# A decoder layer on eight cores: the MLP's norm applied behind its products, the last down unit stacked, and every engine's calls in a new order

## The chip, the cores and the metric

The kernel runs on all 8 cores of one Trainium2 chip. Each core computes 256 of the 2048 tokens (4 of the 32 sequences of 64 tokens) and holds all weights itself; nothing is exchanged. The time is the device time of the slowest core in microseconds (us). Engines: PE multiplies matrices, ACT applies functions and scaled copies, DVE and POOL work element by element, SP issues the DMAs.

## The reference, cut to what matters

```python
# layer 0
mp = memory @ W_mem.T                              # projected memory, 128 -> 256
ctx = softmax(x @ mp.T / 16) @ mp
fused = x + sigmoid(concat(x, ctx) @ W_gate.T + b_gate) * ctx
x = rmsnorm(fused) * norm_w
# layer 1; vm chooses between two sets of weights ("v" and "l") for each token
mixed = where(vm, n(x) @ v_qkv, n(x) @ l_qkv)      # n: rms norm times a weight row
h = x + where(vm, att @ v_dense, att @ l_dense)    # att: causal, 16 heads of 16, rotary q and k
h = h + cctx @ cdense_w                            # cross attention, 16 heads of 8
mi = ln_post_attn_w * (h * rsqrt(mean(h*h) + 1e-6))
out = h + where(vm, silu(mi @ v_gate) * (mi @ v_up) @ v_down,
                    silu(mi @ l_gate) * (mi @ l_up) @ l_down)   # inner width 688
```

## The kernel before

A core's 256 tokens are two tiles of 128 (`t` = 0, 1); in most steps the tokens lie on the 128 rows. Every engine's program is one written list of calls without loops, and an engine works through its list strictly in order, so a call whose wait isn't met holds all that stand behind it on that engine. The order of these lists is what sets the order of the work. Semaphores connect the lists.

Large products are made in three pieces to keep float32 accuracy: an operand is split into a high part (rounded to the fp32r type) and a low part (the rest), and high by high, high by low and low by high are added up in PSUM. The large weights come in 15 chunks (0 to 3 qkv, 4 dense, 5 to 10 gate and up, 11 to 13 down, 14 the last down rows) through a ring of five staging buffers, `stage`: SP loads chunk n into buffer n mod 5 (`load_chunk`), ACT or DVE makes its high part (`split_chunk`, `split_hi`), and DVE or POOL its low part (`split_lo`), after which the buffer may be loaded anew.

The stages of one tile, with the engine of each step: layer 0's softmax and gate; `fused_t` on PE (turned, and masked for the two weight sets by `diag`), `split_ft` on ACT and DVE; `qkv_high`, `qkv_low`, `qkv_values` on PE; `values_out` and `fill_vblk` on ACT; `rotary` on DVE; `keys_t`, `queries_t`, `scores` on PE with `k_out` (DVE) and `q_out` (ACT) between them. Attention `k` (0 self, 1 cross), by halves `c` of the heads: `highest` (DVE), `less_top` (PE), `probs` (the exponential, ACT), `probs_t` (PE), `probs_t_out` (ACT), `values` (PE), `context` (DVE). Then `context_t` (PE), `ctx_t_out` (ACT), `dense` (PE), `add_dense` (DVE); for cross attention `cross_input_t`, `cross_q`, `cross_scores`; `cross_context_t`, `cross_dense` (PE) and `add_cross` (DVE).

The MLP: `x3_weigh` (DVE) multiplies by the weight row into `f`; `squares_x3` (ACT) and `root(3, t)` (POOL) give the norm `rms[:, 3]`; `mi_high` (ACT, L456 on) and `mi_low` (DVE, L744 on) multiply by the norm and split; `mlp_input_t` (PE) turns both parts, `mi_high_out` and `mi_low_out` bring them back. `gate_up(t, j)` makes the gate and up columns of part `j` (256, 256 and 176 wide), `tanh_part` and `mlp` turn them into the inner values `h`, `turn_h` turns these, `split_h` and `h_low` split them, and `down(t)` multiplies by the down weights. 688 is five blocks of 128 and 48 left over: the sixth unit of `down` has 64 rows. For t = 0 it is three products of 64 rows by 512 columns (both weight sets side by side in one bank); for t = 1 `left_units` makes six of 64 rows by 256 columns, the two sets on different halves of the array. `turn_h` writes the last 64 inner columns onto both row halves, and the host puts the last 48 down rows into both halves of `w_down_left`. `warm_*` calls and `first_warm` are products of zeros that nothing reads.

Of the kernel before, what the change touches and what calls it, by code (L numbers as in the profile page):

```python
# [49 lines left out]
def build_program(nc, a, out):  # L50
    with ExitStack() as ctx:
# [12 lines left out]
        down_hi, down_lo = sb("down_hi", [P, UNITS, E * D], F32R), sb("down_lo", [P, UNITS, E * D], F32R)  # L64
# [60 lines left out]
        both, minus_half = sb("both", [P, NT]), sb("minus_half", [P, 1])  # L125
        idle = sb("idle", [P, 2 * P], F32R)
# [67 lines left out]
        chunks.append((a["w_down_left"], P, E * D, down_hi[:, FULL], down_lo[:, FULL]))  # L194
# [31 lines left out]
        ck_mm, ck_r, cv_r = sem("ck_mm"), sem("ck_r"), sem("cv_r")  # L226
        idle_set, b_hi_r, b_lo_r = sem("idle_set"), sem("b_hi_r"), sem("b_lo_r")
# [28 lines left out]
        def _(sp):  # L256
# [19 lines left out]
            load_chunk(6)
            load_chunk(8)
            load_chunk(7)
            load_chunk(9)
            load_chunk(10)  # L280
            load_chunk(13)
            load_chunk(11)
            load_chunk(14)
            load_chunk(12)
# [6 lines left out]
        def _(act):  # L291
# [183 lines left out]
            act.preload_act_table(ACT.Exp)  # L475
            q0_out()
            wmt_out()
            c_tok_out(0)
            c_tok_out(1)
            mask_tables()  # L480
            bias_high()
            exp0()
            gm_out()
            p0_t_out()
            split_chunk(1)
            am_out(0)
            diagonals(0)
            trig_out()
            am_out(1)
            gate(0)  # L490
            diagonals(1)
            gate(1)
            split_chunk(2)
            squares_f(0)
            split_ft(0)
            split_ft(1)
            squares_g(0)
            squares_f(1)
            split_chunk(4)
            squares_g(1)  # L500
            trig_scale(0)
            residual(0)
            split_chunk(5)
            values_out(0)
            trig_scale(1)
            fill_vblk(0)
            q_out(0)
            split_chunk(6)
            split_chunk(8)
            values_out(1)  # L510
            q_out(1)
            probs(0, 0, 0)
            probs(0, 0, 1)
            probs_t_out(0, 0, 0)
            residual(1)
            probs_t_out(0, 0, 1)
            fill_vblk(1)
            probs(1, 0, 0)
            probs(1, 0, 1)
            ctx_t_out(0)  # L520
            ck_blocks()
            probs_t_out(1, 0, 0)
            split_chunk(10)
            probs_t_out(1, 0, 1)
            squares_x2(0)
            x2_t_out(0)
            split_chunk(9)
            cq_out(0)
            ctx_t_out(1)
            split_chunk(13)  # L530
            probs(0, 1, 0)
            probs(0, 1, 1)
            probs_t_out(0, 1, 0)
# [944 lines left out]
```

## Time and profile before

| | us |
|---|---|
| median of 3 runs (85.51 to 85.64) | 85.6 |
| the profiled execution | 85.7 |
| its span on the slowest core (core 1) | 83.9 |
| spans of the other cores | 82.7 to 83.8 |
| PE busy | 78.3 (93%) |
| ACT busy | 47.4 (56%) |
| DVE busy | 43.1 (51%) |
| POOL busy | 31.0 (37%) |

The span runs from the first to the last instruction of a core; 1.8 us of the execution's 85.7 lie around it. Busy is the time in which at least one instruction of the engine was under way; the matmuls overlap, so that a PE that starts a product every 0.12 us, each 0.28 us long, is busy throughout. The distance between two starts tells what a product costs there. The granted clock of PE is 1.000 in this execution on seven cores and 0.999 on one.

### The profile page before, as it was taken

Reading aid. Unit: us, or ns where it says so; the run is one execution under the profiler, and the core shown is the slowest. Engines: PE = TensorE matmul, PEld = TensorE weight load, DVE = VectorE, ACT = ScalarE, POOL = GpSimd, SP = SyncE. Lnnn points to the kernel's source line nnn. Section 1 sums busy time; section 2 is a strip of 40 time slices with the busy share of each in tenths; the row PEclk is TensorE's granted clock in tenths of the full one; section 3 lists DMA queues with packets and bytes.
Section 4 is the critical chain, followed back from the end, with each engine's and each line's share of the span. In section 5 each row is a group of like instructions: output and inputs, shape, how many; then the busy total and the mean of one; then the engine's idle time right before and its main releaser. Section 6 shows DMA issues by size and latency. Waiting matters only on the chain.

```text
span 83.9 us, 1632 instructions; the slowest of 8 cores (82.7 to 83.9 us)
## 1 busy us (share of the span) xinstructions
PE 78.3 (93%) x618; PEld 62.9 (75%) x618; DVE 43.1 (51%) x117; ACT 47.4 (56%) x117; POOL 31.0 (37%) x33
## 2 busy tenths in 40 slices
PE   4999999999999999999979979999999999999960
PEld 4977766778979668887558757888898679866850
DVE  1102768799698836384581373806385135402520
ACT  6007846999887797899729779824526303201000
POOL 4600000056999993002894285666104700000000
PEclk9999999999999999999999999999999999999999
DMA  2898999596871392810040001600000000000101
GB/s 21 286 161 263 308 328 331 180 266 203 207 258 47 54 279 40 301 53 0 0 100 33 0 0 10 240 8 0 0 0 0 0 0 0 8 0 0 55 8 63
DMA packets 3321, 8.61 MB, mean 103 GB/s; under 512 B 369, under 2 KB 882, under 8 KB 3314
## 3 DMA queue, kind: packets, MB, share of 16 engines
q1 hardware_dynamic: 3314, 8.52, 34.8%
q8 instruction: 5, 0.08, 0.4%
q14 instruction: 2, 0.02, 0.1%
HBM read 8.25 MB, written 0.26 MB: 101 GB/s over the span
## 4 chain that ended last, share of the span: by engine, by line
PE 87%; DVE 4%; ACT 4%; issue 1%; DVEq 0%
PE ps L919 78%; PE ps L1155 4%; ACT sm L425 2%; DVE top L696 2%; PE ps L1250 1%; PE ps L1199 1%; PE ps L1181 1%; PE ps L1009 1%; DVE inv L704 1%; DVE ctx_n L708 1%; ACT sm L293 1%; DVE y L584 1%; ACT vblk L308 0%; ACT w_l L293 0%; DVE cctx_n L708 0%
## 5 line engine op out<-in xcount | busy, mean ns | idle before, releaser
L848 POOL TENSOR_TENSOR gu_lo<-stage,gu_hi 128x1024 fp32r<-128x1024 f32 (+1 forms) x6 | 12.8, 2143 | 0.8 <-ACT gu_hi L293 0.8
L852 POOL TENSOR_TENSOR rms<-mean_sq,minus_half 128x1 f32<-128x1 f32 x6 | 3.8, 639 | 20.2 <-ACT kblk L308 9.9
L848 POOL TENSOR_TENSOR down_lo<-stage,down_hi 128x512 fp32r<-128x512 f32 (+1 forms) x4 | 7.3, 1831 | 7.4 <-ACT down_hi L293 7.4
L919 PE MATMUL ps<-gu_hi,t_hi 128*128 128x512 f32 (+1 forms) x24 | 9.5, 396 | 0.0
L919 PE MATMUL ps<-gu_lo,t_hi 128*128 128x512 f32 (+1 forms) x24 | 8.9, 372 | 0.0
L919 PE MATMUL ps<-idle 128*128 128x256 f32 x31 | 7.4, 377 | 1.2 <-DVE idle L587 1.2
L468 ACT ACTIVATE h<-ps 128x256 f32<-128x256 f32 (+1 forms) x6 | 2.2, 362 | 9.5 <-PE ps L919 9.5
L919 PEld LDWEIGHTS ps<-idle 128*128 128x128 f32 x31 | 5.7, 256 | 2.1 <-DVE idle L587 1.2
L581 DVE TENSOR_TENSOR h_lo<-ps,h_hi 128x256 fp32r<-128x256 f32 x6 | 2.5, 422 | 6.7 <-ACT h_hi L293 6.7
L919 PE MATMUL ps<-gu_hi,t_lo 128*128 128x512 f32 (+1 forms) x24 | 6.0, 371 | 0.0
L919 PE MATMUL ps<-down_hi,h_hi 128*128 128x256 f32 (+3 forms) x18 | 6.0, 352 | 0.0
L696 DVE TENSOR_REDUCE top<-ps 128x8 fp32r<-128x512 f32 x8 | 5.1, 685 | 1.5 <-PE ps L919 1.5
L1155 PE MATMUL ps<-ident,sm 128*128 128x128 f32 x32 | 5.1, 281 | 0.8 <-ACT sm L425 0.6
L293 ACT ACTIVATE gu_hi<-stage 128x1024 fp32r<-128x1024 f32 (+1 forms) x6 | 5.8, 974 | 0.0
L919 PE MATMUL ps<-qkv_hi,t_hi 128*128 128x512 f32 (+1 forms) x16 | 5.6, 352 | 0.0
L919 PE MATMUL ps<-down_hi,h_lo 128*128 128x256 f32 (+3 forms) x18 | 5.5, 318 | 0.0
L919 PE MATMUL ps<-down_lo,h_hi 128*128 128x256 f32 (+3 forms) x18 | 5.4, 318 | 0.0
L919 PE MATMUL ps<-qkv_lo,t_hi 128*128 128x512 f32 (+1 forms) x16 | 5.4, 339 | 0.0
L919 PEld LDWEIGHTS ps<-gu_hi,t_hi 128*128 128x128 f32 x24 | 4.5, 188 | 0.9 <-issue 0.2
L293 ACT ACTIVATE sm<-ps 128x512 f32<-128x512 f32 x8 | 4.7, 601 | 0.8 <-PE ps L1155 0.6
L293 ACT ACTIVATE h_hi<-ps 128x256 fp32r<-128x256 f32 x6 | 2.3, 381 | 4.8 <-PE ps L919 4.7
L919 PEld LDWEIGHTS ps<-gu_lo,t_hi 128*128 128x128 f32 x24 | 4.5, 188 | 0.6
(180 smaller groups left out, 186.7 us busy)
## 6 DMA issues: line engine op xcount, KB each, us to landing
stage<-in_w_gu SPq DMA_DIRECT2D x4, 512.0 KB, 6.3
stage<-in_w_qkv SPq DMA_DIRECT2D x4, 384.0 KB, 8.1
stage<-in_w_down SPq DMA_DIRECT2D x2, 512.0 KB, 4.6
stage<-in_w_gu SPq DMA_DIRECT2D x2, 352.0 KB, 4.5
stage<-in_w_dense SPq DMA_DIRECT2D x1, 512.0 KB, 9.3
w_late<-in_w_late SPq DMA_DIRECT2D x1, 512.0 KB, 9.7
xw<-in_xw SPq DMA_DIRECT2D x1, 384.0 KB, 3.9
gxf<-in_gxf SPq DMA_DIRECT2D x1, 313.0 KB, 6.1
```

The costliest lines, as they stand in the source:

```text
L293: return act.activation(out_, in_, ACT.Copy, scale=scale)
L425: act.activation(sm[:, t, c, :].rearrange("p (j n) -> p j n", j=2), half_banks(t, c), ACT.Exp, scale=float(HD) ** -0.5 if k == 0 else rms[ ...
L468: act.activation(h_part(t, j), ps[:, part_bank(t, j), 0:PARTS[j]], ACT.Tanh, scale=0.5).then_inc(th_r, 1)
L581: return dve.tensor_tensor(out_, full, f32(hi_part), ALU.subtract)
L584: return dve.scalar_tensor_tensor(out=out_, in0=in0, scalar=factor, in1=in1, op0=ALU.mult, op1=ALU.add)
L696: dve.tensor_reduce(top[:, t, c, :].rearrange("p (j g) -> p j g", j=2), half_banks(t, c).rearrange("p j (g s) -> p j g s", s=S), AX_X, ALU ...
L704: dve.reciprocal(inv[:, t, :, :], pv[:, :, 2 * width:block_]).then_inc(inv_r[k], 1)
L708: last = dve.tensor_tensor(to[:, :, e, :], pv[:, :, e * width:(e + 1) * width], inv[:, t, :, e:e + 1].to_broadcast([P, PAIRS, width]), ALU ...
L848: pool.tensor_tensor(lo, stage[0:rows, n % RING, 0:cols], f32(hi), ALU.subtract).then_inc(w_lo_r[n % RING], 1)
L852: pool.tensor_tensor(rms[:, n, t:t + 1], mean_sq[:, n, t:t + 1], minus_half[:, :], ALU.pow).then_inc(rms_r[n], 1)
L919: return pe.matmul(o, lhs, rhs, start=start, stop=stop, skip_group_check=True)
L1155: last = pe.transpose(ps[:, SC(t, c), i * P:(i + 1) * P], sm[:, t, c, i * P:(i + 1) * P], ident[:, :])
```

## The change

Four things are done.

1. `mi_high` and `mi_low` no longer multiply by the norm and `mi_high` doesn't wait for it. POOL's new `mlp_factors(t)` makes `norm_half` (half the norm), by which `tanh_part` scales, and `out_factor` (half the pick of the weight set times the norm squared), by which `result` scales.
2. The last down unit's high and low weights stand stacked on the rows: rows 0 to 63 of `down_hi[:, FULL]` hold the high part and rows 64 to 127 the low part (`split_left_lo` on DVE, in place of POOL's `split_lo(14)`). `h`'s last columns stand on both row halves already, so that one product of 128 rows makes two of the three pieces.
3. `down(1)` makes the left unit by set, in two banks, one behind the other.
4. The calls of SP, ACT, DVE, POOL and PE are listed in another order. There are 14 leading products of zeros (15 before), then 5 (4 before); six `warm_gate` as before, one of them now inside the qkv products; three more pairs stand elsewhere.

```diff
@@ ACT
             def mi_high(t):
                 act.wait_ge(mi_r, t + 1)
-                act.wait_ge(rms_r[3], t + 1)
-                copy(mi_hi[:, t, :], f[:, t, 0:D], rms[:, 3, t:t + 1]).then_inc(mi_hi_r, 1)
+                copy(mi_hi[:, t, :], f[:, t, 0:D]).then_inc(mi_hi_r, 1)
...
             def tanh_part(t, j):
                 act.wait_ge(gu_mm, part_count(t, j))
-                act.activation(h_part(t, j), ps[:, part_bank(t, j), 0:PARTS[j]], ACT.Tanh, scale=0.5).then_inc(th_r, 1)
+                act.wait_ge(norm_half_r, t + 1)
+                act.activation(h_part(t, j), ps[:, part_bank(t, j), 0:PARTS[j]], ACT.Tanh, scale=norm_half[:, t:t + 1]
+                               ).then_inc(th_r, 1)
@@ DVE
+            def split_left_lo():
+                n, upper = LEFT_CHUNK, slice(HALF, P)
+                _, _, cols, hi, _ = chunks[n]
+                dve.wait_ge(w_hi_r[n % RING], turn(n))
+                lo_part(hi[upper], stage[upper, n % RING, 0:cols], hi[upper]).then_inc(w_lo_r[n % RING], 1)
...
             def mi_low(t):
                 dve.wait_ge(mi_hi_r, t + 1)
-                dve.scalar_tensor_tensor(out=mi_lo[:, t, :], in0=f[:, t, 0:D], scalar=rms[:, 3, t:t + 1],
-                                         in1=f32(mi_hi[:, t, :]), op0=ALU.mult, op1=ALU.subtract).then_inc(mi_lo_r, 1)
+                lo_part(mi_lo[:, t, :], f[:, t, 0:D], mi_hi[:, t, :]).then_inc(mi_lo_r, 1)
@@ POOL
+            def mlp_factors(t):
+                pool.wait_ge(rms_r[3], t + 1)
+                pool.tensor_scalar(norm_half[:, t:t + 1], rms[:, 3, t:t + 1], 0.5, None, ALU.mult).then_inc(norm_half_r, 1)
+                pool.wait_ge(half_r, 1)
+                pool.tensor_scalar(out_factor[:, :, t], pick_half[:, :, t], rms[:, 3, t:t + 1], rms[:, 3, t:t + 1],
+                                   ALU.mult, ALU.mult).then_inc(out_factor_r, 1)
@@ PE, down(t)
-                def left_units():
-                    terms = [(h_hi, down_hi), (h_hi, down_lo), (h_lo, down_hi)]
...
+                def left_unit(bank, cols, first, stop):
+                    w = down_hi[:, FULL, cols]
+                    o = ps[:, bank, 0:cols.stop - cols.start]
+                    mm(o, h_hi[:, FULL, tile(t)], w, first, False)
+                    return mm(o, h_lo[:, FULL, tile(t)], w, False, stop)
                 if t == 0:
-                    units(H(t), slice(0, E * D), range(UNITS), 0, FULL).then_inc(down_mm, 1)
+                    units(H(t), slice(0, E * D), range(FULL), 0, None)
+                    pe.wait_ge(w_lo_r[LEFT_CHUNK % RING], turn(LEFT_CHUNK))
+                    left_unit(H(t), slice(0, E * D), False, True).then_inc(down_mm, 1)
                 else:
                     units(H(t), slice(0, D), range(FULL), 0, None)
-                    left_units().then_inc(down_mm, 1)
+                    pe.wait_ge(h_lo_r, part_count(t, len(PARTS) - 1))
+                    left_unit(H(t), slice(0, D), False, True).then_inc(down_mm, 1)
+                    left_unit(G(t), slice(D, E * D), True, False)
                     units(G(t), slice(D, E * D), range(FULL), None, FULL - 1).then_inc(down_mm, 1)
@@ PE, the list of calls: two lines of many
             mlp_input_t(0)
-            warm_norm()
-            warm_norm()
-            cross_context_t(1)
+            cross_dense(1)
             gate_up(0, 0)
-            cross_dense(1)
+            mlp_input_t(1)
```

On ACT, around the first exponentials of self attention (`sm<-ps` in `probs`; `v_tok` is `values_out`, `res` is `residual`, `vblk` is `fill_vblk`, `trig_s` is `trig_scale`, `gu_hi` and `dense_hi` are weight splits, `q_t` is `q_out`), before:

```order
30 L293 ACTIVATE v_tok<-ps,rms 128x256
31 L293 ACTIVATE trig_s<-trig,rms 128x32
32 L293 ACTIVATE vblk<-v_tok 64x8x16 x4
33 L293 ACTIVATE q_t<-ps 128x256
34 L293 ACTIVATE gu_hi<-stage 128x1024 x2
35 L293 ACTIVATE v_tok<-ps,rms 128x256
36 L293 ACTIVATE q_t<-ps 128x256
37 L425 ACTIVATE sm<-ps 128x512 x2
```

and with the change, the same stretch of ACT's list:

```order
24 L296 ACTIVATE v_tok<-ps,rms 128x256
25 L296 ACTIVATE res<-res,rms 128x256
26 L296 ACTIVATE vblk<-v_tok 64x8x16 x4
27 L296 ACTIVATE trig_s<-trig,rms 128x32
28 L296 ACTIVATE gu_hi<-stage 128x1024
29 L296 ACTIVATE q_t<-ps 128x256
30 L296 ACTIVATE dense_hi<-stage 128x1024
31 L296 ACTIVATE v_tok<-ps,rms 128x256
32 L296 ACTIVATE vblk<-v_tok 64x8x16 x4
33 L296 ACTIVATE q_t<-ps 128x256
34 L296 ACTIVATE gu_hi<-stage 128x1024
35 L428 ACTIVATE sm<-ps 128x512 x2
```

The first tile's `residual`, the second tile's `fill_vblk` and one weight split more now stand between the first `values_out` and the first `probs`.

On PE, where the MLP begins (`sm` turned is `probs_t`, `cvblk,sm` are `values` of cross attention, `cctx_n` turned is `cross_context_t`, `diag,mi_*` is `mlp_input_t`, `w_late,cctx_t` is `cross_dense`, `gu_*` is `gate_up`), before:

```order
116 L1155 MATMUL ps<-ident,sm 128x128 x8
117 L919 MATMUL ps<-idle 128x256
118 L919 MATMUL ps<-cvblk,sm 64x18 x16
119 L919 MATMUL ps<-diag,mi_hi 128x256 x2
120 L919 MATMUL ps<-diag,mi_lo 128x256 x2
121 L919 MATMUL ps<-idle 128x256 x2
122 L1211 MATMUL ps<-ident,cctx_n 128x128
123 L919 MATMUL ps<-gu_hi,t_hi 128x512
```

and with the change:

```order
120 L939 MATMUL ps<-w_late,cctx_t 128x256
121 L939 MATMUL ps<-cvblk,sm 64x18 x16
122 L939 MATMUL ps<-idle 128x256 x2
123 L1231 MATMUL ps<-ident,cctx_n 128x128
124 L939 MATMUL ps<-diag,mi_hi 128x256 x2
125 L939 MATMUL ps<-diag,mi_lo 128x256 x2
126 L939 MATMUL ps<-w_late,cctx_t 128x256
127 L939 MATMUL ps<-gu_hi,t_hi 128x512
```

The second tile's `cross_context_t` has moved ahead of the first tile's `mlp_input_t`, and its `cross_dense`, which stood behind the first `gate_up`, ahead of it. The second tile's `mlp_input_t` now follows the first `gate_up` directly; it stood behind the second one.

On PE in `down(1)`, the left unit between the first bank and the second, before:

```order
218 L919 MATMUL ps<-down_hi,h_hi 128x256
219 L919 MATMUL ps<-down_lo,h_hi 128x256
220 L919 MATMUL ps<-down_hi,h_lo 128x256
221 L919 MATMUL ps<-down_hi,h_hi 128x256 x2
222 L919 MATMUL ps<-down_lo,h_hi 128x256 x2
223 L919 MATMUL ps<-down_hi,h_lo 128x256 x2
```

and with the change:

```order
218 L939 MATMUL ps<-down_hi,h_hi 128x256
219 L939 MATMUL ps<-down_lo,h_hi 128x256
220 L939 MATMUL ps<-down_hi,h_lo 128x256
221 L939 MATMUL ps<-down_hi,h_hi 128x256
222 L939 MATMUL ps<-down_hi,h_lo 128x256
223 L939 MATMUL ps<-down_hi,h_hi 128x256
224 L939 MATMUL ps<-down_hi,h_lo 128x256
```

Six products on half the rows have become four on all rows.

## Rows read from the trace of the kernel before

**Rows 1.** The page: engines on the chain that ended last, shares of the span.

```profile
PE 87%; DVE 4%; ACT 4%; issue 1%; DVEq 0%
```

**Rows 2.** The chain of waits: start us, us, what.

```profile
43.43 0.69 ACT sm L425
...
81.27 0.48 DVE y L584
```

**Rows 3.** Timeline of PE, the left units: start us, us, engine, line, what.

```profile
74.76 0.40 PE L919 MATMUL ps<-down_hi,h_lo 128*128 128x512 f32 x1
...
75.99 0.33 PE L1250 MATMUL ps<-ident,h 128*128 128x128 f32 x1
...
78.38 0.28 PE L919 MATMUL ps<-down_hi,h_lo 128*128 128x256 f32 x1
78.59 0.38 PE L919 MATMUL ps<-down_hi,h_hi 64*128 64x256 f32 x2
...
79.14 0.39 PE L919 MATMUL ps<-down_hi,h_hi 128*128 128x256 f32 x1
79.36 0.28 PE L919 MATMUL ps<-down_lo,h_hi 128*128 128x256 f32 x1
79.48 0.28 PE L919 MATMUL ps<-down_hi,h_lo 128*128 128x256 f32 x1
```

**Rows 4.** Timeline of PE: the first `dense`, and the MLP's first products.

```profile
35.83 0.47 PE L919 MATMUL ps<-dense_hi,ctx_hi 128*128 128x512 f32 x1
...
53.84 0.51 PE L919 MATMUL ps<-gu_hi,t_hi 128*128 128x512 f32 x1
...
56.76 0.59 PE L919 MATMUL ps<-w_late,cctx_t 128*128 128x256 f32 x2
...
57.42 0.40 PE L919 MATMUL ps<-gu_lo,t_hi 128*128 128x512 f32 x1
57.66 0.40 PE L919 MATMUL ps<-gu_hi,t_hi 128*128 128x512 f32 x1
```

**Rows 5.** Timeline of ACT from the first `values_out`; in brackets idle before.

```profile
23.28 0.47 ACT L293 ACTIVATE v_tok<-ps,rms 128x256 f32<-128x256 f32 x1 [0.61 <-PE ps L919]
...
23.87 1.27 ACT L293 ACTIVATE vblk<-v_tok 64x128 f32<-64x128 f32 x4
25.60 0.39 ACT L293 ACTIVATE q_t<-ps 128x256 f32<-128x256 f32 x1 [0.46 <-PE ps L1115]
26.01 2.01 ACT L293 ACTIVATE gu_hi<-stage 128x1024 fp32r<-128x1024 f32 x2
...
29.40 1.20 ACT L425 ACTIVATE sm<-ps 128x512 f32<-128x512 f32 x2 [0.24 <-PE ps L919]
...
41.00 0.38 ACT L293 ACTIVATE ctx_hi<-ps 128x256 fp32r<-128x256 f32 x1 [0.28 <-PE ps L1181]
```

**Rows 6.** Timeline of ACT, cross attention's last probabilities to the MLP's input.

```profile
49.31 1.34 ACT L425 ACTIVATE sm<-ps,rms 128x512 f32<-128x512 f32 x2 [0.54 <-PE ps L919]
...
50.95 1.07 ACT L293 ACTIVATE sm<-ps 128x512 f32<-128x512 f32 x2
51.91 0.51 ACT L293 ACTIVATE mi_hi<-f,rms 128x256 fp32r<-128x256 f32 x1
```

**Rows 7.** Timeline of POOL and DVE beside it: weight split, norm, `x3_weigh` twice.

```profile
48.54 2.35 POOL L848 TENSOR_TENSOR gu_lo<-stage,gu_hi 128x1024 fp32r<-128x1024 f32 x1 [0.39 <-ACT gu_hi L293]
50.20 0.97 DVE L738 TENSOR_TENSOR f<-res,w_late 128x256 f32<-128x256 f32 x1
51.12 0.55 POOL L852 TENSOR_TENSOR rms<-mean_sq,minus_half 128x1 f32<-128x1 f32 x1 [0.23 <-ACT vblk L308]
...
57.85 0.43 DVE L738 TENSOR_TENSOR f<-res,w_late 128x256 f32<-128x256 f32 x1
```

**Rows 8.** The page: DMA issues, KB each, us from issue to landing.

```profile
stage<-in_w_gu SPq DMA_DIRECT2D x2, 352.0 KB, 4.5
stage<-in_w_dense SPq DMA_DIRECT2D x1, 512.0 KB, 9.3
```

More of the change, by code:

```diff
@@ L125, in build_program @@
         both, minus_half = sb("both", [P, NT]), sb("minus_half", [P, 1])
+        norm_half, out_factor = sb("norm_half", [P, NT]), sb("out_factor", [P, E, NT])
         idle = sb("idle", [P, 2 * P], F32R)
@@ L475, in _ @@
             act.preload_act_table(ACT.Exp)
+            wmt_out()
             q0_out()
-            wmt_out()
+            mask_tables()
             c_tok_out(0)
-            c_tok_out(1)
-            mask_tables()
             bias_high()
@@ L483, in _ @@
             gm_out()
+            c_tok_out(1)
             p0_t_out()
-            split_chunk(1)
[L486 to L492, printed above, removed]
+            am_out(0)
+            am_out(1)
+            diagonals(0)
+            diagonals(1)
+            gate(0)
+            gate(1)
+            split_chunk(1)
             split_chunk(2)
-            squares_f(0)
             split_ft(0)
             split_ft(1)
+            squares_f(0)
+            trig_out()
             squares_g(0)
             squares_f(1)
-            split_chunk(4)
[L500 to L509, printed above, removed]
+            trig_scale(0)
+            squares_g(1)
+            values_out(0)
+            residual(0)
+            fill_vblk(0)
+            trig_scale(1)
+            split_chunk(5)
+            q_out(0)
+            split_chunk(4)
             values_out(1)
+            fill_vblk(1)
             q_out(1)
+            split_chunk(7)
             probs(0, 0, 0)
@@ L788, in _ @@
             fuse(1)
+            split_lo(1)
+            split_hi(3)
             split_lo(2)
-            split_hi(3)
+            split_lo(3)
             weigh(0)
+            split_ft(0)
             weigh(1)
-            split_lo(3)
-            split_ft(0)
             split_ft(1)
@@ L798, in _ @@
             k_out(0)
+            ones_in_blocks()
             rotary(1, 1)
@@ L896, in _ @@
             root_both(0)
-            root(0, 1)
-            cross_q_weights()
             root_both(1)
             split_lo(5)
+            cross_q_weights()
+            root(0, 1)
             split_lo(4)
+            split_lo(7)
+            split_lo(9)
+            root(2, 0)
+            root(2, 1)
+            split_lo(10)
             split_lo(6)
+            root(3, 0)
+            mlp_factors(0)
             split_lo(8)
-            root(2, 0)
-            split_lo(9)
-            split_lo(10)
+            root(3, 1)
+            mlp_factors(1)
             split_lo(13)
-            root(2, 1)
-            split_lo(7)
-            root(3, 0)
-            split_lo(14)
+            split_lo(12)
             split_lo(11)
-            root(3, 1)
-            split_lo(12)
         @block.tensor
@@ L1379, in _ @@
-            warm_norm()
-            cross_context_t(1)
+            cross_dense(1)
             gate_up(0, 0)
-            cross_dense(1)
+            mlp_input_t(1)
             gate_up(0, 1)
+            gate_up(0, 2)
+            gate_up(1, 0)
             turn_h(0, 0)
-            mlp_input_t(1)
-            gate_up(0, 2)
+            gate_up(1, 1)
             turn_h(0, 1)
-            gate_up(1, 0)
             turn_h(0, 2)
-            gate_up(1, 1)
             turn_h(1, 0)
             gate_up(1, 2)
+            down(0)
@@ L1393, in _ @@
             turn_h(1, 1)
-            down(0)
             turn_h(1, 2)
```

193 lines of the change are left out of this document (95 added, 98 removed).

## The prediction

> **What bounds the kernel now.** I read the page first: 87% of the chain that ended last is PE's [rows 1], so what counts is PE's own work plus the moments in which PE waits for an exponential, a maximum or a copy. The chain of waits then shows where: up to 53.84 it leaves PE again and again, as at 43.43 for ACT's exponential [rows 2]; from `gate_up(0, 0)` at 53.84 [rows 4] it never leaves PE until DVE's last `y` at 81.27 [rows 2]. So there are two regimes. Behind 53.84 PE is closed: a product taken out there shortens the kernel by its distance to the next start. Ahead of it, PE's work is partly free, and the order decides how early `gate_up(0, 0)` can begin. The sum is made against the profiled execution, 85.7, of which 1.8 lie around the span of 83.9; the median of the runs is 85.6, so what I say in differences holds for both within 0.1.
>
> **The left unit.** For t = 0, three half-height products of 512 columns: the last full one starts at 74.76 and the next thing at 75.99 [rows 3]. A 512-column product costs 57.66 - 57.42 = 0.24 in a closed row [rows 4], so the unit took 75.99 - 74.76 - 0.24 = 0.99. That is 0.27 more than three such products; I read the rest as the change to half height and back. Now two full-height products: 0.48. Saved 0.51. For t = 1, six products of 256 columns in pairs: 79.14 - 78.38 - 0.12 = 0.64, with 0.12 for one such product (79.48 - 79.36) [rows 3]. Now four, 0.48. Saved 0.16. Together 0.7. All of it lies in the closed part. The bounds: if the switch of height isn't saved, 0.7 - 2 x 0.27 = 0.15; above, 0.7, since the products themselves are priced by rows of the same width. The low part moves from POOL to DVE, where it has over 10 us until `down(0)`.
>
> **`cross_dense(1)`.** It stood inside the closed part: from 56.76 to the product behind the next one, 57.42, less one product: 0.66 - 0.24 = 0.42 [rows 4]. It goes ahead of `gate_up(0, 0)`, beside `mi_high_out(0)`, for which PE waits there anyway (the copy takes about as long, 0.5 to 0.6 as the 512-column copies in [rows 6]). So 0.4 leaves the closed part; what it costs ahead is in the next sum.
>
> **The norm edit by itself: nothing.** In the first tile POOL's root ran from 51.12 to 51.67, while ACT made two copies until 51.91 and took `mi_high` at once [rows 6, 7]. The wait on the norm ended inside work that ACT does first anyway. In the second tile it ends early against a closed PE. The new waits: `tanh_part` waits for `norm_half`, made from a root that is done some 5 us before; behind it on ACT stand only tanh and splits of the same stage. `result` waits for `out_factor`, due some 25 us later. `mlp_factors` is four small POOL operations, bounded from above by the root's 0.55 each [rows 7], ahead of `split_lo(8)`, which `gate_up(0, 1)` needs over 2 us after it is made. If that cover went, each 0.1 on POOL would be 0.1 on PE. Bounds 0 and +1.1, taken 0.
>
> **The order up to the first `gate_up`.** I follow the new lists by hand with durations of the old trace, and the reader gets the landmarks.
> - Front: `scores0` no longer stands behind products that wait for `gxf`, but `exp0` now stands behind `mask_tables` and `c_tok_out(0)` on ACT. I get 0.2 to 0.3 earlier at the gate, and lose it again on DVE, where three weight splits and `weigh(0)` now precede the first `split_ft`. The first `values_out` comes at 23.2, as before (23.28 [rows 5]).
> - ACT from there to the first `probs`: before, 6.1 us (23.28 to 29.40), with idle times of 0.46 and 0.24 that the rows show and a like one of 0.4, so 5.0 of work [rows 5]. Now `residual(0)` (0.4 by its width, that of `v_tok`, 0.47 long with overlap), a second `fill_vblk` (1.27) and a third split (1.0) stand there too: 5.0 + 2.7 = 7.7, somewhat less as they run back to back; I take 7.5. The first `probs` at 30.7, **1.3 later** than 29.40.
> - From there both tiles' halves alternate on ACT (`probs` 0.6 each, copies 0.54 each [rows 5, 6]): four and four with one `residual`, 5.0. Before, the second tile's stood behind waits and splits. `dense(0)` starts at 36.4 instead of 35.83 [rows 4], but the second tile has caught up: its `ctx_t_out`, behind three splits, comes at 38.9 instead of 41.00 [rows 5].
> - Cross attention: the first exponential at 43.5 instead of 43.43 [rows 2], since `ck_blocks` (four copies) has moved in front of `cq_out(0)`. The second tile's scores are made before the first tile's probabilities are turned, and its exponentials come at 47.0 instead of 49.31 [rows 6].
> - `mi_high(0)` at 50.5 instead of 51.91 [rows 6]. But `cross_context_t(1)` now stands ahead of `mlp_input_t(0)` on PE and waits for DVE's `context(1, 1)`, until 51.4. Then both parts of `mlp_input_t(0)`, `cross_dense(1)`, and `gate_up(0, 0)` at **52.8 instead of 53.84** [rows 4]: 1.0 earlier. A walk of some sixty steps, each good to 0.05: I give it 0.5 to 1.6.
>
> **The sum.** 0.7 + 0.4 + 1.0 = 2.1; a few turns of `h` now stand together, for which I take nothing. 85.7 - 2.1 = 83.6, with 83.0 to 84.1 for this case (1.6 and 0.5 in place of 1.0).
>
> **A rule weighed.** `x3_weigh(0)` took 0.97 where POOL's split (48.54 to 50.89) was under way, and 0.43 in the second tile, where none was [rows 7]: 0.5 of waiting. In the new order POOL splits nothing at 50.1, so I count 0.43 there; with 0.97, `mi_high(0)` would come at 51.0, still before 51.4, and the sum stays. But `split_lo(8)` (2.35 long) now runs from about 51.8 to 54.2, over the second tile's `x3_weigh` and near `mi_low`.
> The Trainium skill (SBUF — State Buffer, on the port that VectorE and GpSimd share) says that a VectorE instruction with two SBUF inputs and a GpSimd one that reads SBUF exclude each other for the whole instruction, the first to start having its way. By that rule, the trace agrees, and rival B below is its doing.
>
> **The rivals.**
> - A. Only the two edits in the closed part pay; the 1.3 that ACT loses before the first `probs` eats what the second tile gains, and `gate_up(0, 0)` stays at 53.8. For it: that slip is the surest number of my walk, all first-tile landmarks up to cross attention are late or level. Against: PE waits at 53.8 for the end of a chain through the second tile, too, and that one is 2 us earlier. 85.7 - 1.1 = 84.6.
> - B. `mlp_input_t(1)` comes too early for its data. It now starts 2.9 after `gate_up(0, 0)`, at 55.7, rather than behind the second `gate_up`. Its chain from `cross_dense(1)` at 52.7: `add_cross` and `x3_weigh` (0.9), blocked until split_lo(8) ends at 54.2, then 0.4, `mi_high` 0.5, `mi_low` 0.5: 55.6. It just fits; if POOL is 0.5 to 1 later, PE stands as long. Then 84.4.
> - C. Slower: a weight chunk is late. On ACT `split_chunk(9)` now stands ahead of `ctx_t_out(1)`. Its load waits for the low part of chunk 4, on POOL behind chunk 5's low part, the query weights and a root, at 32.5 by my walk. The two 352 KB loads took 4.5, the 512 KB of chunk 4 took 9.3 when others were under way [rows 8]. So it lands between 37.0 and 41.8, and ACT is there at 37.1. Each us later is 1 us on the kernel: it eats the gain from a landing of 6.7 us on, and at 9.3 the time is 88.3. Middle of these, 87.0. For it: ACT is in order and four stages stand behind. Against: only two or three loads are under way then.
>
> **The numbers.** Forecast (83.6) 0.60, A 0.19, B 0.07, C 0.09, and 0.05 for a gain beyond 1.6 in the order. The range of 8 in 10 is 82.8 to 85.2: it takes in A and B, and leaves out C and the far end. A change of 0.2% (0.17 us) is about what a measurement can tell. Faster: the forecast, A, B and the far end, less a little for A turning to nothing: 0.87. Within 0.2%: 0.04. Slower: 0.09.
>
> **What would show it.** In the new profile: two full-height products of 512 columns and four of 256 in `down`, no change of height there, 0.24 and 0.12 apart; the first exponential near 30.7; the second tile's `ctx_t_out` near 38.9; no idle time on ACT before `split_chunk(9)`; the cross exponentials of the second tile near 47; `gate_up(0, 0)` near 52.8 and from there to the last `y` 26.3 without a wait, where it was 27.4. The forecast is wrong if `gate_up(0, 0)` starts later than 53.4, if PE waits behind it at `mlp_input_t(1)`, or if the closed part is not a good 1.1 shorter.

## The result, and the profile after

The changed kernel takes 85.09 us (median of five runs, 84.85 to 85.26), the kernel before in runs beside it 85.64 (85.51 to 85.64). The ratio is 0.9924, with a 95% interval of 0.9898 to 0.995: 0.55 us faster, where 2.1 had been worked out. The time lies in the range given, but near its end, where the range had been drawn to take in rival A's 84.6. Only a quarter of the forecast gain came. In the profiled execution the time is 85.09 too, 83.3 of it the span. A few executions of any of these kernels, the kernel before too, run slower than the rest (up to 95.1 us), and the ratios leave them out.

The page of the changed kernel: engines on the chain that ended last, shares of the span (before: [rows 1]).

```profile
PE 71%; ACT 11%; DVE 6%; DMA 5%; issue 3%; DVEq 0%
```

PE has lost 16 points of the chain, ACT and DVE have gained 9, and 5 are a load at the start. What changed where the MLP begins is told by three timelines of the changed kernel, slowest core (7): start us, us, engine, line, what, in brackets idle before. First PE, at the first `dense` and around the first `gate_up` (with [rows 4] of before):

```profile
36.79 0.47 PE L939 MATMUL ps<-dense_hi,ctx_hi 128*128 128x512 f32 x1
...
52.46 0.33 PE L1231 MATMUL ps<-ident,cctx_n 128*128 128x128 f32 x1 [0.32 <-DVE cctx_n L719]
...
53.16 0.70 PE L939 MATMUL ps<-w_late,cctx_t 128*128 128x256 f32 x2
53.72 0.50 PE L939 MATMUL ps<-gu_hi,t_hi 128*128 128x512 f32 x1
...
56.45 1.20 PE L939 MATMUL ps<-gu_hi,t_lo 128*128 128x512 f32 x4 [0.61 <-DVE t_lo L761]
57.49 0.40 PE L939 MATMUL ps<-diag,mi_hi 128*128 128x256 f32 x2
```

`gate_up(0, 0)` starts at 53.72 (53.84 before), `cross_dense(1)` stands ahead of it as it should, and 2 us into it PE waits for `t_lo`, a wait that the kernel before doesn't have. DVE and POOL at that place, and the last `y` (81.27 before, [rows 2]):

```profile
54.35 1.44 DVE L749 TENSOR_TENSOR f<-res,w_late 128x256 f32<-128x256 f32 x1
55.72 0.68 DVE L761 CAST t_lo<-ps 128x512 fp32r<-128x512 f32 x1
...
51.75 0.55 POOL L863 TENSOR_TENSOR rms<-mean_sq,minus_half 128x1 f32<-128x1 f32 x1 [3.68 <-ACT vblk L311]
52.40 0.44 POOL L869 TENSOR_SCALAR norm_half<-rms 128x1 f32<-128x1 f32 x1
...
53.13 2.39 POOL L859 TENSOR_TENSOR gu_lo<-stage,gu_hi 128x1024 fp32r<-128x1024 f32 x1
...
80.68 0.48 DVE L595 SCALAR_TENSOR_TENSOR y<-ps,out_factor,res 128x256 f32<-128x256 f32 x1 [1.51 <-PE ps L939]
```

`x3_weigh(1)` (`f<-res,w_late`) takes 1.44 instead of 0.43 ([rows 7] has both lengths, with and without a split beside it), because POOL's `split_lo(8)` runs from 53.13 to 55.52. And `mi_low_out(0)` (`t_lo<-ps`), which now stands behind it in DVE's list, starts at 55.72. POOL had stood idle for 3.68 before its root, though the high part it splits from had been ready since 43.1, where ACT's split ended.

The norm edit may have a share in this, which no run separates. Its first two operations on POOL, `mlp_factors(0)`, take the time from 52.40 to 53.13. Without them `split_lo(8)` would have begun at about 52.40 and ended 0.7 earlier, at about 54.8; `x3_weigh(1)` would have ended 0.27 behind that, as here, and `t_lo` would have been ready near 55.7, just when PE asks for it. This is an estimate from these rows.

ACT around the first exponentials, same core (before: [rows 5]):

```profile
23.13 0.48 ACT L296 ACTIVATE v_tok<-ps,rms 128x256 f32<-128x256 f32 x1 [0.77 <-PE ps L939]
...
29.37 0.38 ACT L296 ACTIVATE q_t<-ps 128x256 f32<-128x256 f32 x1
...
30.74 1.24 ACT L428 ACTIVATE sm<-ps 128x512 f32<-128x512 f32 x2
...
36.55 2.41 ACT L296 ACTIVATE gu_hi<-stage 128x704 fp32r<-128x704 f32 x3
38.91 0.38 ACT L296 ACTIVATE ctx_hi<-ps 128x256 fp32r<-128x256 f32 x1
...
44.21 0.69 ACT L428 ACTIVATE sm<-ps,rms 128x512 f32<-128x512 f32 x1 [0.44 <-PE ps L939]
...
51.63 0.42 ACT L296 ACTIVATE mi_hi<-f 128x256 fp32r<-128x256 f32 x1
```

**Two distances.** Absolute starts of different cores don't compare: each core's span begins at its own first instruction, and the first `values_out` stands at 21.69 on core 4 of the changed kernel and at 23.13 on core 7. From there on the cores of the kernel before agree within 0.06, and so do those of the changed kernel. So I measure two distances: the *front*, from the first `values_out` to `gate_up(0, 0)`, and the *closed part*, from there to the last `y`.

| | front | closed part | both |
|---|---|---|---|
| before | 30.56 | 27.43 | 57.99 |
| changed | 30.59 | 26.96 | 57.55 |

The front has gained nothing (the 0.12 between 53.84 and 53.72 is the cores' different beginning), the closed part 0.47, of 1.1 expected.

### The profile page after: what moved, and what is told of

Read it like the earlier page. It is cut to its first block, busy times and chain, and to the rows that moved or that the text cites. A ratio compares the mean times of both kernels' runs of the same rounds, so it can differ in the third digit from the quotient of the medians.

```text
span 83.3 us, 1634 instructions; the slowest of 8 cores (81.8 to 83.3 us)
## 1 busy us (share of the span) xinstructions
PE 76.2 (92%) x615; PEld 62.0 (74%) x615; DVE 43.7 (52%) x118; ACT 48.4 (58%) x117; POOL 31.2 (37%) x36
## 4 chain that ended last, share of the span: by engine, by line
PE 71%; ACT 11%; DVE 6%; DMA 5%; issue 3%; DVEq 0%
PE ps L939 61%; PE ps L1175 6%; DMA xw<-in_xw 5%; ACT vblk L296 3%; ACT ckblk L296 2%; DVE f L749 2%; PE ps L1270 1%; PE ps L1029 1%; DVE res L595 1%; ACT dense_hi L296 1%; ACT v_tok L296 1%; ACT q_t L296 1%; DVE top L707 1%; ACT sm L428 1%; DVE t_lo L761 1%
## 5 line engine op out<-in xcount | busy, mean ns | idle before, releaser
L859 POOL TENSOR_TENSOR down_lo<-stage,down_hi 128x1024 fp32r<-128x1024 f32 (+1 forms) x3 | 6.1, 2034 | 4.0 <-ACT down_hi L296 4.0
L471 ACT ACTIVATE h<-ps,norm_half 128x256 f32<-128x256 f32 (+1 forms) x6 | 2.7, 452 | 7.4 <-PE ps L939 7.4
L939 PE MATMUL ps<-down_hi,h_hi 128*128 128x256 f32 (+1 forms) x18 | 5.8, 324 | 0.0
L939 PE MATMUL ps<-down_hi,h_lo 128*128 128x256 f32 (+1 forms) x18 | 5.7, 319 | 0.0
L939 PEld LDWEIGHTS ps<-gu_hi,t_lo 128*128 128x128 f32 x24 | 4.3, 188 | 1.7 <-DVE t_lo L761 1.0
L939 PE MATMUL ps<-down_lo,h_hi 128*128 128x256 f32 (+1 forms) x15 | 4.8, 318 | 0.0
```

The costliest lines, as they stand in the source:

```text
L859: pool.tensor_tensor(lo, stage[0:rows, n % RING, 0:cols], f32(hi), ALU.subtract).then_inc(w_lo_r[n % RING], 1)
L939: return pe.matmul(o, lhs, rhs, start=start, stop=stop, skip_group_check=True)
```

## The experiments

All compute the full result. Ratios are to the kernel before, run beside each of them. Differences between experiments are read from the two distances (core that the page shows unless said otherwise), since the three groups of runs were made on different chips.

| kernel | median us | ratio (95%) | front | closed |
|---|---|---|---|---|
| changed | 85.09 | 0.9924 (0.9898 to 0.995) | 30.59 | 26.96 |
| e1 left unit alone | 85.68 | 0.9986 (0.9958 to 1.0015) | 30.51 | 27.29 |
| e2 norm edit alone | 85.69 | 0.999 (0.9957 to 1.0023) | 30.54 | 27.41 |
| e3 low copy first | 84.38 | 0.9822 (0.9786 to 0.9859) | 30.60 | 26.11 |
| e4 POOL's split first | 84.15 | 0.9785 (0.9748 to 0.9821) | 30.60 | 26.10 |
| e5 left unit, later split | 85.05 | 0.9927 (0.9896 to 0.9957) | 30.53 | 26.60 |
| e6 norm edit undone | 88.59 | 1.0322 (1.0296 to 1.0348) | 32.93 | 28.51 |
| e7 two splits moved | 84.28 | 0.9828 (0.9799 to 0.9858) | 30.59 | 26.09 |
| e8 order alone | 89.23 | 1.0386 (1.0352 to 1.0421) | 32.92 | 29.33 |
| e9 query first | 84.8 | 0.9883 (0.9858 to 0.9908) | 31.16 | 26.09 |
| e10 e3, e4, e7, e9 together | 83.83 | 0.9766 (0.9743 to 0.9789) | 30.22 | 26.10 |
| e11 order, POOL's split first | 86.2 | 1.0029 (1.0001 to 1.0056) | 31.02 | 26.99 |
| e12 e4, norm edit undone | 85.49 | 0.9946 (0.9916 to 0.9976) | 31.02 | 26.13 |

For e11 and e12 the distances are those of core 3 and core 5, at full clock.

### The wait in `gate_up(0, 0)`: e3 and e4

Two ways to take the same wait away, both on the changed kernel. e3, on DVE:

```diff
+            mi_low_out(0)
             add_cross(1)
             x3_weigh(1)
-            mi_low_out(0)
```

> The changed kernel with DVE's mi_low_out(0) ahead of add_cross(1) and x3_weigh(1), where it stood before the change. Theory: in the changed kernel PE waits in gate_up(0, 0) from 55.7 to 56.45 for t_lo, which DVE makes only after x3_weigh(1) (1.44 us there, 0.43 alone); here t_lo is ready at 53.9, the wait goes, 0.7 us less: 84.4. x3_weigh(1) is still blocked by POOL's split_lo(8) until 55.5, and mlp_input_t(1) is due at 56.5, so it just fits. Rival (my forecast's rival B): the blocked x3_weigh(1) then holds up mlp_input_t(1) instead, and the gain is 0.2 us or less.

e4, on POOL:

```diff
+            split_lo(8)
             root(3, 0)
             mlp_factors(0)
-            split_lo(8)
```

> The changed kernel with POOL's split_lo(8) ahead of root(3, 0), in POOL's idle time from 48.1 to 51.7. Theory: x3_weigh(1) is no longer blocked, takes 0.43 again and mi_low_out(0), though still behind it, is done by 55.5, just before PE asks for it at 55.7: 0.7 us less, 84.4. Rival: x3_weigh(1) is slow for a cause other than POOL's split (DVE behind ACT or PE on the same data); then it stays at 1.4 and the time at 85.1. If instead split_lo(8) blocks something else earlier (context(0, 1) has one SBUF input and should not care), the time rises.

e3 came to 84.38, e4 to 84.15; 84.4 was expected of both. Timelines of DVE and PE in e3 (core 6):

```profile
53.41 0.69 DVE L761 CAST t_lo<-ps 128x512 fp32r<-128x512 f32 x1 [0.60 <-PE ps L939]
...
54.47 1.40 DVE L749 TENSOR_TENSOR f<-res,w_late 128x256 f32<-128x256 f32 x1
...
53.80 0.50 PE L939 MATMUL ps<-gu_hi,t_hi 128*128 128x512 f32 x1
...
55.77 1.10 PE L939 MATMUL ps<-gu_hi,t_lo 128*128 128x512 f32 x4
```

and in e4 (core 5):

```profile
48.04 2.37 POOL L859 TENSOR_TENSOR gu_lo<-stage,gu_hi 128x1024 fp32r<-128x1024 f32 x1
...
54.36 0.43 DVE L749 TENSOR_TENSOR f<-res,w_late 128x256 f32<-128x256 f32 x1
54.71 0.68 DVE L761 CAST t_lo<-ps 128x512 fp32r<-128x512 f32 x1
...
53.73 0.51 PE L939 MATMUL ps<-gu_hi,t_hi 128*128 128x512 f32 x1
...
55.71 1.09 PE L939 MATMUL ps<-gu_hi,t_lo 128*128 128x512 f32 x4
```

In e3 `x3_weigh(1)` is blocked as in the changed kernel (1.40) and nothing waits for it any longer; in e4 it isn't blocked (0.43) and the low copy behind it is in time. Either way the low products start 1.97 or 1.98 behind the first one instead of 2.73, and the closed part falls from 26.96 to 26.1. So the wait needs both: the block of 1.0 and the place in DVE's list. It costs 0.86, which is 0.75 at the low products and 0.11 because products just behind a wait are a little further apart (56.45 to 57.49 is 1.04, 55.71 to 56.64 in e4 is 0.93).

The Trainium skill (SBUF — State Buffer, "SBUF: two separate sides") has the rule for this: of a VectorE instruction with two SBUF inputs and a GpSimd one that reads SBUF, the one that starts first holds the shared port for its whole instruction, and the other waits. The three kernels agree with it in what blocks: with a split under way `x3_weigh(1)` took 1.44 and 1.40 and ended 0.27 and 0.28 behind the split's recorded end; with none it took 0.43. They agree less well in the length: behind a full block all of its 0.43 would follow, an estimate that is 0.15 above what was measured, and the measured lengths decide.

### The left unit: e1 and e5

Both are the kernel before with the stacked left unit alone; they differ in where DVE makes its low part. e1:

```diff
             mi_low_out(1)
+            split_left_lo()
             mlp(0, 1)
```

> The kernel before with only the last down unit stacked (its low part made by DVE's split_left_lo behind mi_low_out(1), POOL's split_lo(14) left out). Theory as predicted: the closed part loses 0.51 us in down(0) and 0.16 in down(1), together 0.7: ratio 0.992 (85.6 to 84.9), and the stretch from gate_up(0, 0) to the last y 27.4 becomes 26.7. Rival 1: a full-height product costs nothing less than the half-height ones plus their switch, 0.1 to 0.2 us: ratio 0.998 to 0.999. If this rival holds, the missing gain of the change lies in the left unit.

e5:

```diff
             h_low(0, 2)
+            split_left_lo()
             mlp(1, 0)
```

> The kernel before with the last down unit stacked, as in the first experiment, but with DVE's split_left_lo behind h_low(0, 2) instead of ahead of mlp(0, 1). Theory: the unit itself is worth 0.7 us, and the first experiment lost 0.6 of it because split_left_lo (0.69 us on DVE) held up mlp(0, 1), and that turn_h(0, 1) on PE; here DVE stands idle at that place, so 84.9, ratio 0.992. Rival: DVE's stop in the first experiment cost nothing and the closed part is held elsewhere; then 0.998 again.

e1 is no faster. The chain of waits in e1 shows why (start us, us, what):

```profile
61.58 0.69 DVE down_hi L589
...
62.30 0.43 DVE h L765
...
63.23 0.44 PE ps L1258 x2
```

PE waits there for `h` of part 1, and the split (`down_hi L589`, 0.69) stands ahead of it on DVE: 0.69 of the unit's gain is given back (27.29 against e5's 26.60). The 0.7 that was expected of e1 missed by that; its rival has the number but not the reason. Moved behind that work, e5 has a closed part of 26.60, 0.83 shorter than before. The unit as timed on PE in e5 (core 4), t = 0 and the middle of t = 1 (before: [rows 3]; e5 was expected at ratio 0.992 and has 0.9927):

```profile
74.97 0.40 PE L927 MATMUL ps<-down_hi,h_hi 128*128 128x512 f32 x1
...
75.44 0.27 PE L1258 MATMUL ps<-ident,h 128*128 128x128 f32 x1
...
77.91 0.28 PE L927 MATMUL ps<-down_hi,h_hi 128*128 128x256 f32 x1
...
78.38 0.28 PE L927 MATMUL ps<-down_hi,h_hi 128*128 128x256 f32 x1
78.50 0.28 PE L927 MATMUL ps<-down_lo,h_hi 128*128 128x256 f32 x1
```

75.44 - 74.97 = 0.47 and 78.38 - 77.91 = 0.47, as forecast (0.48 each): the change of height is saved. The 0.83 lies above the upper bound of 0.7, and the rows place the rest behind the unit, where the prediction had stopped counting. Before, the product that follows the return to full height comes 79.36 - 79.14 = 0.22 later ([rows 3]); in e5 the same two are 78.50 - 78.38 = 0.12 apart. At t = 0 the turn of `h` behind the unit is followed by the next at a distance of 0.26 before and 0.20 in e5. The unit is worth the same in the new order: e11 and e12 differ in it alone, 26.99 - 26.13 = 0.86.

### The norm edit: e2, e6, e12

e2 is the kernel before with the norm edit alone (`mlp_factors(t)` behind `root(3, t)` on POOL):

```diff
             root(3, 0)
+            mlp_factors(0)
...
             root(3, 1)
+            mlp_factors(1)
```

> The kernel before with only the norm edit (mi_high and mi_low without the norm, mlp_factors(t) behind root(3, t) on POOL). Theory: nothing, within 0.2%, since the root ended inside copies that ACT makes first; gate_up(0, 0) starts at 53.8 as before. Rival: mi_high and mi_low are shorter (a plain copy 0.42 for 0.51, a subtraction 0.42 for 0.48) and stand on the path into gate_up(0, 0): up to 0.2 us faster.

It changes nothing, as forecast. e6 is the changed kernel with the norm put back, `mlp_factors` left out and `tanh_part` and `result` as before; the part that matters here:

```diff
             def mi_high(t):
                 act.wait_ge(mi_r, t + 1)
-                copy(mi_hi[:, t, :], f[:, t, 0:D]).then_inc(mi_hi_r, 1)
+                act.wait_ge(rms_r[3], t + 1)
+                copy(mi_hi[:, t, :], f[:, t, 0:D], rms[:, 3, t:t + 1]).then_inc(mi_hi_r, 1)
```

> The changed kernel with the norm edit undone (mi_high waits for the norm and multiplies by it, no mlp_factors), order and stacked unit kept. Theory: in the new order the norm edit is worth something, since mi_high(0) starts at 51.63 right behind squares_x3(0) and the root ends only at 52.3: mi_high(0) 0.7 later, mi_low(0) to 53.3, gate_up(0, 0) 0.4 to 0.5 later, and the second tile's root stands behind split_lo(8) too: 85.5 to 85.8. Rival, the prediction's sentence (the norm edit by itself nothing): 85.1, unchanged.

It is 3.5 us slower than the changed kernel, a clear miss. Timelines in e6 of PE, DVE and POOL (core 5):

```profile
52.54 0.50 PE L928 MATMUL ps<-diag,mi_hi 128*128 128x256 f32 x2 [0.17 <-ACT mi_hi L295]
54.54 0.80 PE L928 MATMUL ps<-diag,mi_lo 128*128 128x256 f32 x2 [1.50 <-DVE mi_lo L755]
...
56.42 0.63 PE L928 MATMUL ps<-gu_lo,t_hi 128*128 128x512 f32 x1
56.84 0.63 PE L928 MATMUL ps<-gu_hi,t_hi 128*128 128x512 f32 x1
...
52.52 1.97 DVE L755 SCALAR_TENSOR_TENSOR mi_lo<-f,rms,mi_hi 128x256 fp32r<-128x256 f32 x1 [0.53 <-ACT mi_hi L295]
...
51.85 2.35 POOL L858 TENSOR_TENSOR gu_lo<-stage,gu_hi 128x1024 fp32r<-128x1024 f32 x1
```

`mi_high(0)` now waits for the root, `mi_low(0)` comes after `split_lo(8)` has begun and is blocked until it has ended (1.97 instead of 0.48), and PE stands for 1.50. Then products of 512 columns follow 0.42 apart, not 0.235, and the granted clock is 0.50: the lower level of 1.2 GHz. The granted clock and PE's busy time in two stretches, core 5 and then core 2 of the same execution (us, us, PE busy with its count, PEclk, DMA share, GB/s):

```profile
54.00:56.00 2.00, 1.46 (x5) 0.50 0.31 78
56.00:58.00 2.00, 2.00 (x6) 0.50 0.91 293
...
54.00:56.00 2.00, 2.00 (x11) 1.00 0.80 236
56.00:58.00 2.00, 2.00 (x12) 1.00 0.39 158
```

Core 2 had the same wait (1.50) and kept its clock: 58.64 from the first `values_out` to the last `y`, where core 5 took 61.44. So the waits cost 58.64 - 56.70 = 1.9 against e4, which has neither root wait nor block, and the fall of the clock 2.8 more on core 5. On the other six cores that fell it cost 1.4 to 2.7. The fall comes inside the wait and not behind it: on core 0, whose wait ends at 53.66, the mean from 52.00 to 54.00 is 0.61 already. The slowest of eight cores sets the time.

e12 is e4 with the norm put back, so without the block.

> The changed kernel with the norm edit undone, as in the sixth experiment (88.6), and POOL's split_lo(8) ahead of root(3, 0). Against the fourth experiment (84.15) this is the worth of the norm edit where nothing blocks. Theory: mi_high(0) waits for the root, some 0.4 us, and is longer by 0.1, of which cross_context_t(1) on PE hides a part: 84.3 to 84.6, clock 1.00. Rival: the norm's wait alone is enough to open a gap in which the clock falls: above 86.

85.49 against e4's 84.15. `mi_low(0)` takes 0.48 there; the front is 0.42 longer than e4's (31.02 to 30.60), which is the wait for the root and the longer copy and subtraction, and most cores show only that. But core 3 of the profiled execution, the slowest, fell to the low level (the second row is a stretch as above):

```profile
51.75 0.51 PE L928 MATMUL ps<-diag,mi_hi 128*128 128x256 f32 x2 [0.17 <-ACT mi_hi L295]
...
54.00:56.00 2.00, 2.00 (x7) 0.50 0.00 0
```

Products are 0.42 to 0.43 apart from 53.82 to 55.95, 58.71 for both parts together where core 5 has 57.15. Its longest wait in the 8 us before is 0.32, for DVE's `cctx_n`, the same as in e4; what e12 has more is the one of 0.17 for `mi_hi` and the distance of 0.52 between the two halves of `mlp_input_t` (51.75 to 52.27), 0.32 in e4. Runs lie between 84.75 and 85.94. In 9 of the 12 one core's mean clock is down to 0.98, in the other three (84.75, 84.88, 85.0) none. The norm's wait isn't the only thing that brings this on: one of e4's six runs (86.64) has a core at 0.98 too. But it makes it common: without that wait it is that one run of 31 (changed kernel, e3, e4, e7, e9, e10). The edit that is worth nothing in the old order is worth 0.4 on each core in the new one, and 1.3 in the time; the expectation (84.3 to 84.6) had the 0.4 and not the clock, its rival (above 86) the clock and not the size.

### The order alone: e8 and e11

e8 is the changed kernel with the left unit and the norm edit both undone, so the new order of calls by itself; e11 is e8 with `split_lo(8)` ahead of the root, as in e4.

> The changed kernel with both edits undone, so the kernel before in the new order of calls alone (the norm in mi_high and mi_low, three pieces for the last down unit, POOL's split_lo(14) ahead of split_lo(13)). Theory: 85.1 plus 0.7 for the unit and 0.4 to 0.6 for the norm: 86.2 to 86.4, so the order by itself is slower than the kernel before by 0.6. Rival: the order is worth the 0.4 of cross_dense(1) and its wait of 0.75 goes with the edits: 85.6, level with before.

> The kernel before in the new order alone (both edits undone, as in the eighth experiment, 89.2), with POOL's split_lo(8) ahead of root(3, 0). Theory: the eighth experiment's loss against the kernel before was POOL's split blocking DVE's mi_low(0) for 1.5 us and the granted clock that fell behind that gap; without the block the order is worth its 0.42 of cross_dense(1), less what the norm costs it: 85.2 to 85.6, clock 1.00. Rival: the order itself opens PE's gap, through cross_context_t(1); then it stays above 86.5 with the clock below 1.

e8 takes 89.23, where 86.2 to 86.4 was expected: e6's story again (PE waits 1.49 to 1.50 for `mi_lo` on every core, seven cores fell to a mean clock of 0.96 to 0.98), plus 0.84 for the old left unit (core 0, at full clock: 59.48, e6's core 2 58.64). e11 takes 86.2, 0.3% slower than before: without the block the long wait is gone. On a core at full clock the closed part is 0.44 shorter than before and the front 0.46 longer, 58.01 against 57.99 together. In 10 of its 12 runs one core's mean clock is down to 0.98 or less; the other two took 85.49 and 85.53. So the new order without the norm edit is no gain at all, and the expectation of 85.2 to 85.6 missed by the clock.

### What sets the front: e7, e9, e10

Rival A named the 1.3 that ACT loses before the first `probs`. e7 is e4 with chunk 7's split on ACT moved from ahead of them to the later run of splits (and `split_chunk(6)` and POOL's `split_lo(6)` moved with it):

```diff
-            split_chunk(7)
             probs(0, 0, 0)
...
+            split_chunk(7)
             split_chunk(10)
             split_chunk(9)
-            split_chunk(6)
             ctx_t_out(1)
```

> The changed kernel with split_lo(8) early as in the fourth experiment, and two weight splits taken out of ACT's queue ahead of the attention's chain: split_chunk(7) from ahead of probs(0, 0, 0) to behind ctx_t_out(0), and split_chunk(6) from ahead of ctx_t_out(1) to between the first tile's two cross probs_t_out (POOL: split_lo(8) ahead of split_lo(6)). Theory: ACT's load ahead of dense(0) sets the start of the MLP: the first probs at 29.8 instead of 30.7, dense(0) 0.8 earlier, and of that 0.3 to 0.7 arrives at gate_up(0, 0): 83.5 to 83.9. Rival: PE's own chain through cross attention sets it, and the time stays at 84.15.

e9 is e4 with

```diff
+            q_out(1)
             fill_vblk(1)
-            q_out(1)
```

> The fourth experiment's kernel (changed kernel, split_lo(8) early) with ACT's q_out(1) ahead of fill_vblk(1). Theory: the chain of the changed kernel runs through ACT from 23.1 to 29.8, and scores(1) waits on PE for q_out(1), which stands behind 1.27 us of fill_vblk(1); PE's own chain follows from there. Here q_out(1) comes at 28.7 instead of 29.4 and scores(1) 0.5 earlier; ACT's probs are then next in line and keep a part: 83.7 to 84.0 against 84.15. Rival: the first tile's cross attention sets the start of the MLP, by ck_blocks and cq_out(0) on ACT, and nothing moves: 84.15.

and e10 puts e3, e4, e7 and e9 together.

> All moves together: split_lo(8) early, mi_low_out(0) ahead of add_cross(1), q_out(1) ahead of fill_vblk(1), split_chunk(7) and split_chunk(6) out of the way as in the seventh experiment. Theory: mi_low_out(0) adds nothing to split_lo(8), since both take away the same wait; the two splits, which bought nothing alone because scores(1) waited for q_out(1), buy something once that is early: 83.4 to 83.8. Rival: as 84.15.

ACT in e7 (core 3) and in e10 (core 6):

```profile
22.96 0.48 ACT L296 ACTIVATE v_tok<-ps,rms 128x256 f32<-128x256 f32 x1 [0.77 <-PE ps L939]
...
29.21 0.38 ACT L296 ACTIVATE q_t<-ps 128x256 f32<-128x256 f32 x1
29.49 0.59 ACT L428 ACTIVATE sm<-ps 128x512 f32<-128x512 f32 x1
31.22 0.60 ACT L428 ACTIVATE sm<-ps 128x512 f32<-128x512 f32 x1 [1.14 <-PE ps L939]
```

```profile
23.21 0.48 ACT L296 ACTIVATE v_tok<-ps,rms 128x256 f32<-128x256 f32 x1 [0.75 <-PE ps L939]
...
28.87 0.38 ACT L296 ACTIVATE q_t<-ps 128x256 f32<-128x256 f32 x1 [0.75 <-PE ps L1135]
...
30.44 1.20 ACT L428 ACTIVATE sm<-ps 128x512 f32<-128x512 f32 x2
```

In e7 the first exponential comes 6.53 behind `values_out`, 1.1 earlier than in the changed kernel (7.61), and the front is the same to 0.01: ACT then waits 1.14 for products that stand on PE behind the second tile's scores, and those wait for `q_out(1)`, 6.24 and 6.25 behind `values_out` in the two kernels. That call is on the chain, and ahead of it ACT has not a gap. So e7's rival held and its expectation missed. With `q_out(1)` first (e9), ACT waits 0.75 for that call's product instead, and everything behind it, chunk 7's split among it, is late: the first exponential comes 0.58 later and the front grows by 0.56. ACT's exponentials and the second tile's query therefore hold the front equally, and only both moves together pay: e10's front is 30.22, 0.37 shorter. The expectation for e9 missed for that reason.

e10 is the fastest: 83.83 us (83.4 to 83.8 expected), ratio 0.9766 to before, where the change as given reached 0.9924.

## Why the prediction was right or wrong

The forecast was 83.6 from three terms; 85.09 came. Step by step:

- **The left unit, 0.7: right in its mechanism, a little small.** It is 0.83 in e5. The two pieces priced are 0.47 each, for 0.48 forecast; what the sum left out is that the products just behind the return to full height were further apart too.
- **`cross_dense(1)`, 0.4: right as far as the runs can tell.** No run moves it alone. The whole new order takes 27.43 - 26.99 = 0.44 off the closed part in e11, and from e5's closed part to e4's is 26.60 - 26.10 = 0.50, both with a few turns of `h` that now stand together, for which I had taken nothing. Both terms together: 1.33 for 1.1. The closed part that was forecast, 26.3, is there in e4, at 26.1.
- **The sum left out a moved call: the first failed step.** `mi_low_out(0)` stood ahead of `add_cross(1)` and `x3_weigh(1)` on DVE and now stands behind both. The prediction does not name this call, and its sum has no wait between the high and the low products of `gate_up(0, 0)`. Rival B has the mechanism (a split of POOL's over `x3_weigh(1)`), put its price at 0.8, and looked for the victim 1 us further on, at `mlp_input_t(1)`, which was in time. Price 0.86, shown by e3 and e4. The sentence on the norm edit had named a bound of +1.1 should POOL's cover go, and taken 0; by the estimate above a part of the 0.86 may be that.
- **"The order up to the first `gate_up`", 1.0: the second failed step**, and the larger. 0.0 came. All landmarks up to the second tile's `ctx_t_out` hold (first `values_out` 23.13 for 23.2, first exponential 30.74 for 30.7, `ctx_t_out` 38.91 for 38.9), but `dense(0)` is already at 36.79 for 36.4, 0.4 late. Behind it the walk drifts further: 44.21 for 43.5 at the first cross exponential, which is 0.3 more, then 47.84 for 47.0 at the second tile's, 52.46 for 51.4 at `cross_context_t(1)`, and 53.72 for 52.8 at `gate_up(0, 0)`. The high part of the MLP's input was ready at 51.63 + 0.42 = 52.05; PE took it only behind `cross_context_t(1)`, which waits for DVE's `cctx_n`. Whether that place in the list costs anything no run tells. Between 38.9 and 44.2 the chain runs through DVE's residuals, ACT's square, `x_t`, four `ck_blocks` and `cq_out(0)` without a gap, the scores and the maximum. The chain of waits of the changed kernel there:

```profile
40.43 1.46 ACT ckblk L296 x4
...
42.21 0.70 PE ps L939 x16
42.94 0.70 DVE top L707
...
44.21 0.70 ACT sm L428
```

  DVE's maximum starts 0.73 behind the first of 16 small products (42.21 to 42.94). The prediction doesn't give its sixty steps, so which of them were too short can't be read from it, and no run measures their shares. What the landmarks show is that the misses behind `ctx_t_out` don't cancel, as the range of 0.5 to 1.6 supposed: up to `cross_context_t(1)` all go the same way, 1.06 in sum. What the runs put in the place of the 1.0 is e10: the front moves only when the second tile's query and the splits ahead of the exponentials move together, and then by 0.37.
- **"The norm edit by itself: nothing": true of the old order** (e2), and asked of the wrong one. In the new order the copies that hid the root no longer stand ahead of `mi_high(0)`, and without the edit the kernel is 0.4 us per core and 1.3 in the time slower (e12), and 3.5 with POOL's split where the change puts it (e6).
- **The rivals.** A has the front as it came (53.8), and half of the reason: 1.1 less of the exponentials' slip alone gains nothing (e7), but 0.58 more costs 0.56 (e9). The second tile's query, which A doesn't name, holds the front as much. B is the wait that came, at another instruction. I treated A and B as alternatives; both happened: 85.7 - 1.33 + 0.86 = 85.2, measured 85.09; the first `values_out` of the slowest core stands 0.15 earlier than before (23.13 for 23.28), which is about the rest. C is out: ACT's three splits run back to back at 36.55 without a wait.

In one line, from the first `values_out` to the last `y`: 57.99 - 0.83 - 0.50 + 0.86 + 0.03 = 57.55. That is bookkeeping and no proof, since the terms are differences of the same distances. An independent look at two of them is e11 and e12: 0.44 for the new order where 0.50 stands, 0.86 for the left unit where 0.83 does.

Open: what decides on which cores the clock falls, with the same waits on all of them; which steps of the walk were too short; and what part of the 0.86, if any, is `mlp_factors(0)`'s.

## What to carry to other kernels

When calls are reordered, write down for every moved call, on every engine and not only the busiest, what now stands ahead of it; here one DVE copy, put behind two operations of which POOL blocked one, cost 0.86 of 1.33 us won. Look at where a POOL operation that reads SBUF overlaps a DVE one with two SBUF inputs, and start it in an idle stretch ahead. Judge an edit in the order in which it will live: alone it may be worth nothing and hold the new order together all the same. And a walk of sixty steps can err to one side, as this one did by 1.0; don't trust its errors to cancel, and measure landmarks from another landmark, not from the span's start.

## What the runs showed of the hardware

- A DVE instruction with two SBUF inputs beside a POOL weight split of 2.35 to 2.39 us took 1.40 to 1.97 instead of 0.43 to 0.48, and ended 0.27 to 0.29 behind the split's recorded end (changed kernel, e3, e6).
- In a wait of PE of 1.5 us between short bursts (e6), the granted clock fell to 0.50 (the level of 1.2 GHz, 512 columns 0.42 apart) on seven of eight cores, for a loss of 1.4 to 2.8 us each; one core with the same wait kept 1.00.
- In e12 one core fell where the longest wait was 0.32. In the profiled executions of the changed kernel, e3 and e4 the mean clock stayed at 0.997 to 1.000 on every core, with a wait of 0.61 in the first; one of e4's other runs had a core at 0.98. I had counted gaps of PE at their length only.
- Returning from products of 64 rows to products of 128, the second full product started 0.22 behind the first instead of 0.12 (before against e5).
